# A two-stream Flamingo block on eight cores: keys of attention 0 prepared stream by stream, two of its four masks on ScalarE, new merge orders

## The chip, the cores and the metric

The kernel runs on 8 cores of one Trainium2 chip. Every core works alone on two of the sixteen sequences (128 tokens, 256 channels each), with the same program and the same weights; nothing is exchanged. The two sequences of a core are called stream 0 and stream 1. The metric is the time on the device, in microseconds, of the slowest core. The engines of a core are TensorE (PE: matrix products, written into eight PSUM banks), VectorE (DVE), ScalarE (ACT), GpSimd (POOL) and SyncE (SP, which here only starts transfers). Each engine works through its own instructions in order and waits on semaphores for the others.

## The reference, cut to what matters

```
x = x + tanh(g_xattn[0]) * attention0(layernorm(x), ctx, ctx) @ Wc.T + bc   # 16 heads, 4 key groups of 16 channels
x = x + tanh(g_ffn[0])   * ffn0(layernorm(x))      # silu gate * up, 2 of 4 kept, down; inner size 1024
x = x + tanh(g_xattn[1]) * attention1(layernorm(x), ctx, ctx)               # 32 heads, 8 key groups of 8 channels
x = x + tanh(g_ffn[1])   * moe(layernorm(x))       # 8 experts of 176, top 2 by a router, and a shared one
```

(The bracket of the first line is `tanh(g) * (attention @ Wc.T + bc)`.) Products are taken in a rounded 32-bit format (`float32r`). Where more accuracy is needed an operand is split into a rounded part (hi) and the rest (lo), and both are multiplied.

## The kernel before, in words

Each engine has one generator of steps for each stream, and some generators for work that is done once (keys, weights, constants). A table `ORDER`, one string for each engine, merges them: each character takes the next step of one generator (`0` and `1` are the streams; `k` the keys, `v` the values, `u` the weights of FFN 0, `c` constants, `l` late loads, `m`, `g`, `i`, `r`, `a`, `b` other single ones). So an engine's order is fixed when the program is built, and a step that waits holds up all that stands behind it in its engine's string.

The start of a core is this. The inputs arrive by DMA. DVE takes mean and variance of each stream (L844, L846, L852), POOL the reciprocal root (L361), DVE the normalized queries in hi and lo form (L859, L861, L864), ACT a second copy of hi (L430). PE turns the four parts of the queries into rows (L589, "rows"), into two banks; ACT copies one bank (L433) and DVE the other (L872, the CAST). The context arrives as keys with each channel three times; ACT rounds them (L399), DVE forms hi, hi and lo (L824, `k_split`), and for each key group a masked copy is made that is zero outside the group: four for attention 0 on DVE (L831, `k0`), eight for attention 1 on POOL (L343, `k1`).

Then comes attention 0 for each stream: PE multiplies queries by keys (L628), DVE takes the four maxima (L878), PE turns them (L610) and ACT copies them into the query rows (L442), PE multiplies again with the maximum subtracted (L643), ACT takes the exponential (L452), PE multiplies by the values (L654), ACT copies the result (L455), PE turns it (L570), DVE divides (L886, L892), PE applies Wc (L555), DVE adds to x (L909). `add_bias` (L900) forms `xr = bias * tanh(g) + x` on DVE, once for each stream, from three tiles in SBUF.

Meanwhile ACT rounds the four quarters of the up and gate weights of FFN 0 (L417, `up_hi`) and POOL forms the rest of each (L353, `up_lo`, a subtraction of two tiles in SBUF). FFN 0 begins on PE with L548; after it come its sparsification on DVE, attention 1, the router with its exponential and logarithm on ACT (which need another function table, L392), and the experts.

`idle` (L543) and the loop at L812 multiply zeros, into a bank that the next product overwrites; `IDLE_FIRST` and `IDLE` say how many at which place.

## Time and profile before

| | us |
|---|---|
| median of 3 runs | 105.61 |
| the 3 runs | 103.86, 105.61, 140.24 |
| profiled execution, its time | 104.3 |
| its span, slowest core (7) | 102.8 |
| spans of the 8 cores | 101.0 to 102.8 |

The profiled execution is one run; its span is from the first to the last instruction of core 7, and its time is 1.5 us longer. All rows below are of core 7 unless they say otherwise. In a row of a timeline the first number is the start and the second the time from the start of the first of a group to the end of its last instruction; a bracket at the end says how long the engine was idle before and whose result ended it. `x4` is the number of instructions. Buffer numbers are left out of names there: `k` may be `k0` or `k1`, `xr` the tile of either stream.

### The profile page before, as it was taken

What the parts mean: (1) busy time and instruction counts of PE and PEld (TensorE: products, weight loads), DVE (VectorE), ACT (ScalarE), POOL (GpSimd) and SP (SyncE); (2) the same over time, 40 slices, a digit from 0 to 9 for tenths busy, and PEclk for the clock granted to TensorE, in tenths of its full rate; (3) what the DMA queues carried; (4) which work ended last, traced back from release to release, by engine and by line L of the source; (5) the groups of instructions that cost most, each with busy time, mean ns of one, the idle gap of its engine ahead of it and who ended that gap; (6) DMA issues with size and microseconds to landing.
All of it is one profiled execution on the core that took longest, in us unless ns stands there. A gap on an engine that the chain in (4) does not pass through costs nothing.

```text
span 102.8 us, 1508 instructions; the slowest of 8 cores (101.0 to 102.8 us)
## 1 busy us (share of the span) xinstructions
PE 89.7 (87%) x495; PEld 66.0 (64%) x495; DVE 69.5 (68%) x190; ACT 60.1 (58%) x118; POOL 31.8 (31%) x48
## 2 busy tenths in 40 slices
PE   2996996899899989897997989898896979999990
PEld 2774673446388858685883744543493949999980
DVE  3289999602532999989659999509156387977751
ACT  2324589149973533642343598896659797786510
POOL 1069068863599980000202000000712606000000
PEclk9999999579999999999999999999999999999999
DMA  1979995000000079930000000000099000000002
GB/s 26 281 277 360 184 298 187 6 0 0 0 0 0 3 271 424 439 131 6 0 0 0 0 0 0 0 0 0 6 255 370 10 0 3 0 0 0 6 0 102
DMA packets 4776, 9.37 MB, mean 91 GB/s; under 512 B 272, under 2 KB 3904, under 8 KB 4512
## 3 DMA queue, kind: packets, MB, share of 16 engines
q0 software_dynamic: 1888, 4.87, 15.9%
q1 hardware_dynamic: 2624, 4.14, 14.2%
q10 hardware_dynamic: 256, 0.27, 0.8%
q8 instruction: 4, 0.07, 0.3%
q14 instruction: 4, 0.03, 0.1%
HBM read 6.58 MB, written 0.26 MB: 67 GB/s over the span
## 4 chain that ended last, share of the span: by engine, by line
PE 50%; ACT 22%; DVE 17%; DMA 4%; issue 4%; SPq 0%; DVEq 0%; ACTq 0%
PE bank L548 9%; PE bank L561 9%; ACT pt L452 7%; PE bank L654 7%; ACT L392 5%; PE bank L570 5%; PE bank L555 4%; DMA x<-in_x 4%; PE bank L628 3%; PE bank L589 3%; PE bank L543 3%; PE bank L550 3%; DVE mx L878 3%; DVE xr L900 2%; ACT pt L455 2%
## 5 line engine op out<-in xcount | busy, mean ns | idle before, releaser
L361 POOL TENSOR_TENSOR rs<-ve,neg_half 128x1 f32<-128x1 f32 x8 | 4.7, 588 | 41.9 <-DVE ve L852 41.9
L878 DVE TENSOR_REDUCE mx<-bank 128x4 fp32r<-128x512 f32 x24 | 15.1, 681 | 2.3 <-PE bank L628 2.1
L452 ACT ACTIVATE pt<-bank 128x512 f32<-128x512 f32 x24 | 12.7, 605 | 1.7 <-PE bank L643 1.5
L353 POOL TENSOR_TENSOR up_lo<-staged,up_hi 128x1024 fp32r<-128x1024 f32 x4 | 9.5, 2374 | 6.9 <-ACT up_hi L417 6.9
L543 PE MATMUL bank<-zeros 128*128 128x512 f32 x29 | 11.0, 440 | 0.0
L628 PE MATMUL bank<-k,qt 96*128 96x256 f32 (+1 forms) x32 | 9.7, 374 | 1.1 <-DVE qt L872 0.8
L643 PE MATMUL bank<-qt,k 100*128 100x512 f32 (+1 forms) x24 | 9.2, 442 | 0.7 <-ACT pt L452 0.5
L392 ACT ACT_TABLE_LOAD x6 | 7.7, 1283 | 2.1 <-PEq L1078 2.0
L548 PE MATMUL bank<-w_r,at_hi 128*128 128x352 f32 x32 | 8.2, 338 | 0.7 <-DVE hid L1039 0.7
L654 PE MATMUL bank<-pt,v 128*32 128x512 f32 x48 | 7.3, 681 | 1.1 <-ACT pt L452 1.0
L343 POOL TENSOR_SCALAR k<-k_split,cst 100x256 fp32r<-100x256 f32 x8 | 7.9, 1002 | 0.0
L643 PEld LDWEIGHTS bank<-qt,k 100*128 100x128 f32 (+1 forms) x24 | 4.1, 188 | 5.9 <-ACT pt L452 3.1
L628 PEld LDWEIGHTS bank<-k,qt 96*128 96x128 f32 x32 | 5.6, 198 | 3.5 <-DVE mx L878 1.3
L561 PE MATMUL bank<-w_r,at_lo 128*128 128x352 f32 x32 | 7.7, 323 | 0.0
L506 ACT ACTIVATE pt<-bank,rs 128x176 f32<-128x176 f32 x16 | 6.2, 409 | 2.3 <-PE bank L561 2.0
L548 PE MATMUL bank<-up_hi,at_hi 128*128 128x512 f32 x16 | 6.9, 430 | 0.5 <-ACT at_hi L422 0.5
L570 PE MATMUL bank<-cst,hid 128*128 128x128 f32 x42 | 6.5, 275 | 0.9 <-DVE hid L963 0.9
L555 PE MATMUL bank<-down_f,pt 128*128 128x256 f32 x32 | 7.2, 379 | 0.0
L886 DVE RECIPROCAL rec<-bank 128x16 f32<-128x16 f32 x6 | 1.3, 237 | 8.7 <-PE bank L570 8.7
L812 PE MATMUL bank<-zeros 128*128 128x512 f32 x12 | 5.5, 639 | 1.9 <-DVE zeros L819 1.9
L543 PEld LDWEIGHTS bank<-zeros 128*128 128x128 f32 x29 | 5.7, 209 | 1.5 <-issue 1.0
L555 PEld LDWEIGHTS bank<-down_f,pt 128*128 128x128 f32 x32 | 5.9, 190 | 0.7
(120 smaller groups left out, 195.1 us busy)
## 6 DMA issues: line engine op xcount, KB each, us to landing
w_r<-in_w POOLq DMA_DIRECT2D x1, 3168.0 KB, 10.1
staged<-in_w_up SPq DMA_DIRECT2D x4, 512.0 KB, 8.1
w_r<-in_w POOLq DMA_DIRECT2D x1, 1536.0 KB, 6.6
down_f<-in_w_down SPq DMA_DIRECT2D x2, 512.0 KB, 11.8
x<-in_x SPq DMA_DIRECT2D x2, 128.0 KB, 3.6
wc_f<-in_wc_t SPq DMA_DIRECT2D x1, 256.0 KB, 5.5
out<-x SPq DMA_DIRECT2D x2, 128.0 KB, 1.9
par<-in_params SPq DMA_DIRECT2D x1, 206.0 KB, 4.4
```

Of the source, the lines that this page charges most:

```text
L353: pool.tensor_tensor(up_lo[:, k, cols], up_raw[k][:, cols], up_hi[:, k, cols].bitcast(F32), ALU.subtract)._wait_ge(S["c_up_hi"], 2 * part ...
L392: act.preload_act_table_set(wanted)
L452: act.activation(pt[b][:, g, :], score_bank(b, SLOT_OF[L][SCORES, g])[:, :], ACT.Exp, scale=float(HD[L]) ** -0.5)._wait_ge(q["score"], sco ...
L543: pe.matmul(o[:, :], zeros[:, 0:P], zeros[:, :], start=True, stop=True)
L548: held(pe.matmul(o, a, w_hi[k], start=first and k == 0, stop=False), after if k == 0 else None)
L555: done = held(pe.matmul(o, a[k], w[k], start=first and k == 0, stop=last and k == len(a) - 1), after if k == 0 else None)
L561: done = held(pe.matmul(o, a, w_hi[k], start=False, stop=last and k == len(a_lo) - 1), after if k == 0 else None)
L570: done = held(pe.transpose(o[:, P * k:P * (k + 1)], src(k), ident), after if k == 0 else None)
L628: last = held(pe.matmul(score_bank(b, slot)[:, ng * T * i:ng * T * (i + 1)], qt[b][0:MAX_ROW, t, P * j:P * (j + 1)], k[0:MAX_ROW, ng * t:n ...
L643: pe.matmul(score_bank(b, slot)[:, :], k[rows, g, cols], qt[b][rows, g // ng, :], start=True, stop=True)._wait_ge(*after).then_inc(q["scor ...
L654: last = held(pe.matmul(bk[0][HALF * i:HALF * (i + 1), :], vals[L][:, b, g, :], pt[b][:, g, :], start=four == 0, stop=g >= G - 4, skip_gro ...
L878: dve.tensor_reduce(mx[b][:, t, own * part:own * (part + 1), 0:ng], s, AX.X, ALU.max, negate=True)._wait_ge(q["maxmm"], maxima_before(L) + ...
```

## The change

- `round_keys`: ACT rounds the keys of stream 0 and then those of stream 1, 2 x 128 columns each, instead of all at once.
- `split_keys`: DVE forms `k_split` for each stream apart, and makes the masked copies of the even groups alone, both in one instruction (2 x 128 columns) for each stream. Its semaphore goes up once per stream.
- `mask_odd`, new: ACT makes the masked copies of the odd groups, one instruction for each stream.
- PE waits for both kinds of copy, of its own stream alone.
- `keys_1`: POOL multiplies by the mask and then by 1.0, instead of by the mask alone.
- `IDLE_FIRST` and `IDLE`: 13 zeros instead of 12 at the start, one instead of three before the first rows, others elsewhere.
- `ORDER`: all four strings are new.

```diff
@@ -396,8 +399,19 @@
 
             def round_keys():
                 act.wait_ge(S["ld_key"], 16)
-                act.activation(k_split[:, :, :], k_raw, ACT.Copy)._wait_ge(S["c_ones"], 1).then_inc(S["c_round"], 1)
-                yield
+                for b in range(B):
+                    cols = slice(T * b, T * (b + 1))
+                    held(act.activation(k_split[:, :, cols], k_raw[:, :, cols], ACT.Copy),
+                         (S["c_ones"], 1) if b == 0 else None).then_inc(S["c_round"], 1)
+                    yield
+
+            def mask_odd():
+
+                for b in range(B):
+                    cols = slice(T * b, T * (b + 1))
+                    act.activation(keys[0][:, 1::2, cols], k_split[:, :, cols].bitcast(F32), ACT.Copy,
+                                   scale=masks[0][0:KEY_ROWS, 1:2])._wait_ge(S["c_split"], b + 1).then_inc(S["c_k0_odd"], 1)
+                    yield
 
...
@@ -820,17 +838,17 @@
             dve.memset(k_raw[MAX_ROW:KEY_ROWS, :, :], 1.0).then_inc(S["c_ones"], 1)
 
             def split_keys():
-                dve.wait_ge(S["c_round"], 1)
-                dve.scalar_tensor_tensor(out=k_split[:, :, :], in0=k_raw, scalar=lo_row[0:KEY_ROWS, :],
-                                         in1=k_split[:, :, :].bitcast(F32), op0=ALU.mult, op1=ALU.subtract)._wait_ge(S["ld_const"], 16)\
-                   .then_inc(S["c_split"], 1)
-
-                for g in range(GROUPS[0]):
-                    if g == 0:
-                        dve.wait_ge(S["c_split"], 1)
-                    dve.tensor_scalar(keys[0][:, g, :], k_split[:, g // 2, :].bitcast(F32),
-                                      masks[0][0:KEY_ROWS, g % 2:g % 2 + 1], None, ALU.mult).then_inc(S["c_k0"], 1)
-                yield
+                for b in range(B):
+                    cols = slice(T * b, T * (b + 1))
+                    if b == 0:
+                        dve.wait_ge(S["ld_const"], 16)
+                    dve.scalar_tensor_tensor(out=k_split[:, :, cols], in0=k_raw[:, :, cols], scalar=lo_row[0:KEY_ROWS, :],
+                                             in1=k_split[:, :, cols].bitcast(F32), op0=ALU.mult, op1=ALU.subtract)\
+                       ._wait_ge(S["c_round"], b + 1).then_inc(S["c_split"], 1)
+                    yield
+                    dve.tensor_scalar(keys[0][:, 0::2, cols], k_split[:, :, cols].bitcast(F32), masks[0][0:KEY_ROWS, 0:1], None,
+                                      ALU.mult)._wait_ge(S["c_split"], b + 1).then_inc(S["c_k0_even"], 1)
+                    yield
 
             def split_gate():
                 dve.tensor_tensor(gate_lo, gate_raw, gate_hi.bitcast(F32), ALU.subtract)._wait_ge(S["c_gate_hi"], 1)\
...
-                                            masks[1][0:KEY_ROWS, g % 4:g % 4 + 1], None, ALU.mult),
-                         (S["c_split"], 1) if g == 0 else None).then_inc(S["c_k1"], 1)
+                                            masks[1][0:KEY_ROWS, g % 4:g % 4 + 1], 1.0, ALU.mult, ALU.mult),
+                         (S["c_split"], 2) if g == 0 else None).then_inc(S["c_k1"], 1)
                 yield
 
...
                     if part == 0:
-                        have(S[f"c_k{L}"], ng * (t + 1))
+                        if L == 0:
+                            have(S["c_k0_even"], b + 1)
+                            have(S["c_k0_odd"], b + 1)
+                        else:
+                            have(S["c_k1"], ng * (t + 1))
                         if after:
                             have(*after)
                         idle(b, L, ("query0", "query1")[t], score_bank(b, slot))
...
                 yield
 
-            merge("Act", stream, {"k": round_keys, "g": gates, "i": round_identity, "u": round_weights})
+            merge("Act", stream, {"k": round_keys, "m": mask_odd, "g": gates, "i": round_identity, "u": round_weights})
 
...
 ORDER = {
     "PE": (
-        "010001000100010011101011011010100101001111101000011111000001001001000110101010001010110110111111"
-        "010100011110100000101010111100101000001100111111010111"
...
     (0, 0, 'key1'): 1,
     (0, 0, 'on'): 2,
-    (0, 0, 'query0'): 1,
-    (0, 0, 'rows'): 3,
+    (0, 0, 'query0'): 2,
+    (0, 0, 'rows'): 1,
```

On DVE, at the start of the program. Before, from the end of the statistics to the first maxima of stream 1 (`ht_lo` is the tile of the queries' parts, `_0` and `_1` the streams):

```order
L824 SCALAR_TENSOR_TENSOR k_split<-hid_1,cst,k_split 100x512
L831 TENSOR_SCALAR k0<-k_split,cst 100x256 x4
L859 TENSOR_SCALAR ht_lo_0<-x0_0,mv_0,rs_0 128x256
L861 TENSOR_SCALAR xq_0<-x0_0,mv_0,rs_0 128x256
L852 TENSOR_SCALAR ve_1<-mv_1 128x1
L864 TENSOR_TENSOR ht_lo_0<-xq_0,ht_lo_0 128x256
L900 SCALAR_TENSOR_TENSOR xr_0<-par,tg,x0_0 128x256
L859 TENSOR_SCALAR ht_lo_1<-x0_1,mv_1,rs_1 128x256
L861 TENSOR_SCALAR xq_1<-x0_1,mv_1,rs_1 128x256
L872 CAST qt_0<-bank03 96x512
L864 TENSOR_TENSOR ht_lo_1<-xq_1,ht_lo_1 128x256
L878 TENSOR_REDUCE mx_0<-bank01 128x2x2
```

These twelve rows take stream 0's queries behind all the masking. After, the same place:

```order
L845 SCALAR_TENSOR_TENSOR k_split<-hid_1,cst,k_split 100x2x128
L877 TENSOR_SCALAR ht_lo_0<-x0_0,mv_0,rs_0 128x256
L879 TENSOR_SCALAR xq_0<-x0_0,mv_0,rs_0 128x256
L864 BN_AGGR mv_1<-stat_1 128x2
L849 TENSOR_SCALAR k0<-k_split,cst 100x2x128
L870 TENSOR_SCALAR ve_1<-mv_1 128x1
L882 TENSOR_TENSOR ht_lo_0<-xq_0,ht_lo_0 128x256
L845 SCALAR_TENSOR_TENSOR k_split<-hid_1,cst,k_split 100x2x128
L877 TENSOR_SCALAR ht_lo_1<-x0_1,mv_1,rs_1 128x256
L879 TENSOR_SCALAR xq_1<-x0_1,mv_1,rs_1 128x256
L918 SCALAR_TENSOR_TENSOR xr_0<-par,tg,x0_0 128x256
L882 TENSOR_TENSOR ht_lo_1<-xq_1,ht_lo_1 128x256
```

The first part of the query work of stream 0 (L859, now L877) has moved ahead of all masking, and one mask of four groups' columns has become one of two groups' for stream 0; the second stands behind two maxima. The CAST of stream 0 (L872, now L890) now comes behind the last step of stream 1's queries (L864, now L882).

Further down on DVE, the last three maxima of stream 0 and what follows, before:

```order
L878 TENSOR_REDUCE mx_0<-bank02 128x2x2
L878 TENSOR_REDUCE mx_0<-bank03 128x2x2
L878 TENSOR_REDUCE mx_0<-bank01 128x2x2
L900 SCALAR_TENSOR_TENSOR xr_1<-par,tg,x0_1 128x256
L872 CAST qt_1<-bank13 96x512
```

`add_bias` of stream 1 stands between the maxima of stream 0 and the CAST of stream 1. After, with the CAST of stream 0 and its first maximum in the piece too:

```order
L890 CAST qt_0<-bank03 96x512
L896 TENSOR_REDUCE mx_0<-bank01 128x2x2
L896 TENSOR_REDUCE mx_0<-bank02 128x2x2
L849 TENSOR_SCALAR k0<-k_split,cst 100x2x128
L896 TENSOR_REDUCE mx_0<-bank03 128x2x2
L896 TENSOR_REDUCE mx_0<-bank01 128x2x2
L918 SCALAR_TENSOR_TENSOR xr_1<-par,tg,x0_1 128x256
L890 CAST qt_1<-bank13 96x512
```

The mask for stream 1 stands between the second and third maximum; `add_bias` of stream 1 (L900, now L918) still stands behind the fourth.

On ACT, from the rounding of the identity to the first exponentials. Before:

```order
L403 ACTIVATE ident_r<-cst 128x128
L430 ACTIVATE ht_lo_0<-ht_lo_0 128x256
L408 ACTIVATE tg<-par 128x4
L409 ACTIVATE w13_r<-par 128x2x8
L433 ACTIVATE qt_0<-bank00 96x512
L430 ACTIVATE ht_lo_1<-ht_lo_1 128x256
L433 ACTIVATE qt_1<-bank10 96x512
L417 ACTIVATE up_hi<-staged0 128x1024
L442 ACTIVATE qt_0<-bank00 2x512
L442 ACTIVATE qt_0<-bank02 2x512
L452 ACTIVATE pt_0<-bank03 128x512
```

The first weights are rounded ahead of both copies of maxima. After:

```order
L417 ACTIVATE ident_r<-cst 128x128
L412 ACTIVATE k0<-k_split,cst 100x2x128
L444 ACTIVATE ht_lo_0<-ht_lo_0 128x256
L422 ACTIVATE tg<-par 128x4
L423 ACTIVATE w13_r<-par 128x2x8
L447 ACTIVATE qt_0<-bank00 96x512
L412 ACTIVATE k0<-k_split,cst 100x2x128
L444 ACTIVATE ht_lo_1<-ht_lo_1 128x256
L447 ACTIVATE qt_1<-bank10 96x512
L456 ACTIVATE qt_0<-bank00 2x512
L431 ACTIVATE up_hi<-staged0 128x1024
L456 ACTIVATE qt_0<-bank02 2x512
```

The copy of stream 0's first maxima (L442, now L456) has moved ahead of the first rounding of weights (L417, now L431), and there are two masks more.

On ACT around the router of stream 1. Before:

```order
L501 ACTIVATE pt_0<-bank01,rs_0 128x176
L422 ACTIVATE at_hi_1<-bank10 128x256
L506 ACTIVATE pt_0<-bank02,rs_0 128x176
L506 ACTIVATE pt_0<-bank03,rs_0 128x176
L491 ACTIVATE rt_1<-bank11,rs_1 128x8
L492 ACTIVATE rt_1<-bank11,rs_1 128x8
L392 ACT_TABLE_LOAD
L495 ACTIVATE rt_1<-rt_1 128x8
L458 ACTIVATE ht_hi_0<-bank01 128x256
L498 ACTIVATE rt_1<-rt_1 128x8
L392 ACT_TABLE_LOAD
L506 ACTIVATE pt_0<-bank02,rs_0 128x176
```

`at_hi_1` comes right behind the shared expert's gate of stream 0. After:

```order
L515 ACTIVATE pt_0<-bank01,rs_0 128x176
L520 ACTIVATE pt_0<-bank02,rs_0 128x176
L520 ACTIVATE pt_0<-bank03,rs_0 128x176
L436 ACTIVATE at_hi_1<-bank10 128x256
L472 ACTIVATE ht_hi_0<-bank01 128x256
L520 ACTIVATE pt_0<-bank02,rs_0 128x176
L505 ACTIVATE rt_1<-bank11,rs_1 128x8
L506 ACTIVATE rt_1<-bank11,rs_1 128x8
L395 ACT_TABLE_LOAD
L509 ACTIVATE rt_1<-rt_1 128x8
L512 ACTIVATE rt_1<-rt_1 128x8
L395 ACT_TABLE_LOAD
```

The copy of stream 1's normalized rows (`at_hi_1`) has moved behind two gates of experts of stream 0, and a third gate and the copy `ht_hi_0` ahead of both table loads.

On POOL the first `up_lo` still waits for the first rounding on ACT. The two reciprocal roots of the first layer norm now stand ahead of all constants, the eight masks of attention 1 are spread further (the last stands behind stream 0's third root), and the transfer of `w2` is started ahead of the third roots instead of behind the first of the fourth.

## Rows read from the trace of the kernel before

**Rows 1.** Cores: span in us and mean granted TensorE clock of each.
```profile
core 1: 101.3 us, clock 1.000
...
core 7: 102.8 us, clock 0.983
```

**Rows 2.** Page, second part: TensorE clock granted in 40 slices, in tenths.
```profile
PEclk9999999579999999999999999999999999999999
```

**Rows 3.** Chain of waits, 13 to 20 us, core 7: start us, us, engine and line.
```profile
14.19 2.34 DVE xr L900
```

**Rows 4.** Timeline of VectorE, core 7: start us, us, instruction, shapes, count [idle before].
```profile
5.89 0.74 DVE L824 SCALAR_TENSOR_TENSOR k_split<-hid,cst,k_split 100x512 fp32r<-100x512 f32 x1
6.74 1.42 DVE L831 TENSOR_SCALAR k<-k_split,cst 100x256 fp32r<-100x256 f32 x4
...
8.84 0.51 DVE L864 TENSOR_TENSOR ht_lo<-xq,ht_lo 128x256 fp32r<-128x256 f32 x1
9.26 0.47 DVE L900 SCALAR_TENSOR_TENSOR xr<-par,tg,x 128x256 f32<-128x256 f32 x1
...
11.53 2.74 DVE L878 TENSOR_REDUCE mx<-bank 128x4 fp32r<-128x512 f32 x4
14.19 2.34 DVE L900 SCALAR_TENSOR_TENSOR xr<-par,tg,x 128x256 f32<-128x256 f32 x1
16.45 0.68 DVE L872 CAST qt<-bank 96x512 fp32r<-96x512 f32 x1
```

**Rows 5.** Timeline of ScalarE, core 7, 12 to 23 us.
```profile
12.74 1.05 ACT L417 ACTIVATE up_hi<-staged 128x1024 fp32r<-128x1024 f32 x1
13.81 0.59 ACT L442 ACTIVATE qt<-bank 2x512 fp32r<-2x512 f32 x1
...
15.37 2.07 ACT L452 ACTIVATE pt<-bank 128x512 f32<-128x512 f32 x4
...
21.86 0.60 ACT L455 ACTIVATE pt<-bank 128x512 f32<-128x512 f32 x1 [3.49 <-PE bank L654]
```

**Rows 6.** Timeline of GpSimd, core 7, from the start to 35 us.
```profile
7.52 1.53 POOL L343 TENSOR_SCALAR k<-k_split,cst 100x256 fp32r<-100x256 f32 x1
...
13.87 2.38 POOL L353 TENSOR_TENSOR up_lo<-staged,up_hi 128x1024 fp32r<-128x1024 f32 x1 [3.43 <-ACT up_hi L417]
...
31.21 3.63 POOL L343 TENSOR_SCALAR k<-k_split,cst 100x256 fp32r<-100x256 f32 x4
```

**Rows 7.** Timeline of TensorE, core 7, up to the first product of FFN 0.
```profile
7.13 1.29 PE L543 MATMUL bank<-zeros 128*128 128x512 f32 x3
9.40 0.89 PE L589 MATMUL bank<-ident_r,ht_lo 128*96 128x128 f32 x8 [0.98 <-DVE ht_lo L864]
...
19.86 1.94 PE L654 MATMUL bank<-pt,v 128*32 128x512 f32 x8
...
29.33 0.50 PE L548 MATMUL bank<-up_hi,at_hi 128*128 128x512 f32 x1
```

**Rows 8.** Timeline of core 1, the same stretch.
```profile
16.38 0.67 DVE L872 CAST qt<-bank 96x512 fp32r<-96x512 f32 x1
...
19.16 1.06 PE L654 MATMUL bank<-pt,v 128*32 128x512 f32 x8
...
27.77 0.50 PE L548 MATMUL bank<-up_hi,at_hi 128*128 128x512 f32 x1
```

**Rows 9.** Timeline of VectorE, core 7: the comparison of pairs under a mask.
```profile
34.36 0.41 DVE L934 TENSOR_TENSOR order<-pt 128x256 bf16<-128x256 f32 x1
```

**Rows 10.** Timeline of GpSimd, core 7: eight roots by power.
```profile
80.37 1.65 POOL L376 TENSOR_TENSOR rt<-rt,half 128x8 f32<-128x8 f32 x1 [1.47 <-DVE rt L975]
```

**Rows 11.** Page, fifth part: reciprocal roots by power, one element each.
```profile
L361 POOL TENSOR_TENSOR rs<-ve,neg_half 128x1 f32<-128x1 f32 x8 | 4.7, 588 | 41.9 <-DVE ve L852 41.9
```

**Rows 12.** Timeline of ScalarE, core 7, around the router.
```profile
79.00 0.70 ACT L506 ACTIVATE pt<-bank,rs 128x176 f32<-128x176 f32 x2
...
82.75 1.28 ACT L392 ACT_TABLE_LOAD   x1
```

43 lines of the change are left out of this document (24 added, 19 removed).

## The prediction

> **What bounds the kernel now.** I read the cores first. Core 1 kept its full TensorE clock and ran 101.3 us; core 7, the slowest, had 0.983 on average and ran 102.8 [rows 1]. The page puts core 7's loss into its eighth and ninth slice, 18 to 23 us from the start [rows 2]: there the granted clock falls towards the lower of its two levels (1.2 GHz). Next I compared the same instructions on both cores. The first product of FFN 0 (L548) starts at 29.33 on core 7 and at 27.77 on core 1 [rows 7, 8]. From there to the end both need 73.5 us (102.8 - 29.33, 101.3 - 27.77). So behind L548 the program is rigid, and whatever moves L548 moves the end by the same amount, unless the change touches what comes later.
>
> Then I followed the chain of waits back through the first 29 us. Its largest piece on an engine is DVE's `add_bias` for stream 1 (L900), 2.34 us at 14.19 [rows 3]. The same line took 0.47 for stream 0 [rows 4]. What differs is POOL: its first `up_lo` began at 13.87 and ended at 16.25 [rows 6], and L900, which reads tiles in SBUF, ended 0.28 after it. Behind L900 on DVE stands the CAST of stream 1's rows (16.45), and behind that its maxima. PE, in order, waits for those before it may multiply stream 0's weights by the values (L654, 19.86), and ACT idled 3.49 us for that product [rows 5, 7]. So one blocked addition that nobody needs yet holds both streams. PE, having little to do, then lost its clock: L654 took 1.94 us on core 7 and 1.06 on core 1 [rows 7, 8].
>
> **The start, step by step.** Before, DVE spends 5.89 to 8.16 on `k_split` and four masks, and only then turns to stream 0's queries; the last of these (L864) starts at 8.84 and takes 0.51 [rows 4]. Now only half a `k_split` stands ahead. For 256 columns I take 0.45, between nothing saved against 0.74 and the 0.37 that half would be, near the 0.47 and 0.51 of other operations of that size [rows 4]. The reciprocal root is ready, since `ve_0` no longer waits for stream 1's statistics, and a root takes 0.59 on average [rows 11]. So the queries start near 6.3. L859, L861 and a small step took 0.7 (8.16 to 8.84); one mask of 256 columns (1.42/4 = 0.36) and stream 1's aggregate (about 0.2, my estimate) come in between. L864 then starts at 7.6 and ends at 8.1, against 9.35: 1.25 earlier. PE does not use all of it: its 15 zeros ended at 8.42, each 0.43 [rows 7]; now there are 14, so PE is free at 8.0, and rows start near 8.15 instead of 9.40.
>
> Most of that is given back on DVE, since CAST 0 now stands behind stream 1's queries: second half of the split 0.45, L859 and L861 0.7, L900 0.47, L864 0.5 put CAST 0 at 10.2 and the first maximum at 10.8, against 11.53. Four maxima take 2.74 [rows 4], the second even mask 0.36, so L900 of stream 1 starts at 13.9.
>
> When does POOL's first `up_lo` start? It follows ACT's first rounding by 0.08 (12.74 + 1.05 = 13.79, then 13.87) [rows 5, 6]. That rounding now stands behind ACT's copy of the first maxima, which needs the second maximum (10.8 + 1.37 = 12.2), a turn on PE (four products, half of the 0.89 of eight [rows 7], 0.45) and itself 0.59 [rows 5]: 13.25. The rounding ends at 14.3, `up_lo` begins at 14.4. So L900 goes first, by 0.5 us, and takes 0.47. Both hang on the same maximum, so the margin is 0.5 wherever the start falls; an early or late DMA does not change it.
>
> CAST 1 thus starts at 14.35 instead of 16.45. On core 1, with a full clock, L654 follows CAST 1 by 2.78 (16.38 to 19.16) and L548 follows L654 by 8.61 (27.77) [rows 8]. That would give L654 at 17.1; but it also needs stream 0's four exponentials. They ended at 17.44 (15.37 + 2.07 [rows 5]), and move by only about 0.2, since their second maxima copy still stands behind the rounding. I take L654 at 17.3 and L548 at 25.9, **3.4 earlier** than on core 7: 2.1 by CAST 1, 1.5 by the clock that is not lost (3.41 against 2.78, 9.47 against 8.61), less 0.2 for the exponentials.
>
> **What else is added.** Two masks on ACT, together 512 columns: nothing to 0.6 each by ACT's 0.52 for 512 columns (2.07/4) and 0.59 [rows 5]. They lie beside the queries on DVE, where ACT waited; I take 0. If that cover goes, stream 1's second copy of hi is up to 0.6 late, but its rows on PE wait for CAST 0 at 10.2 anyway. Splitting the rounding of the keys costs ACT one more start, below 0.3, ahead of 6.3: 0. Three more zeros near attention 0, at 0.22 with the full clock (half of the 0.43), lie in waits: 0 to 0.7, taken 0.1. The later starts of w13 and w2 are earlier or alike; 0.
>
> POOL's masks with two multiplications: the trace has only the form with one, 3.63/4 = 0.91 each [rows 6]. POOL waited 3.43 before its first `up_lo`, and follows ACT from there. By the fastest end, a mask costs nothing and nothing is won, since nobody waits for POOL's masks; with x us a mask, POOL's own chain to the last `up_lo` (two masks ahead of the first, two between the others, four subtractions of 2.38, a root 0.6, small steps 0.5, from 9.3) ends at about 20 + 4x. PE needs that result for the second half of its up products, sixteen products of 0.22 to 0.23 behind L548, at 29.6. So 0 for anything up to 2.4 us a mask; doubling, 1.8, is inside.
>
> Here the DVE and POOL overlap again: POOL's first mask now falls at about 9.3 to 10.2, on top of L900 of stream 0 and L864 of stream 1. In the trace DVE's comparison L934, two inputs in SBUF, took 0.41 in the middle of four masks [rows 9, 6], and L864 0.51 at 8.84 under the first mask [rows 4, 6]; neither was held. So I add 0. The Trainium skill (SBUF — State Buffer, Who interferes with whom) says that a DVE instruction with two SBUF inputs contends with any GpSimd instruction that reads SBUF, for its whole length. By that rule CAST 0 would be up to 0.9 later, and L548 about 0.7: 101.7 instead of 101.0. The trace agrees with it for `up_lo` (2.34) and not for these masks.
>
> **Behind L548.** In attention 1 DVE takes a second maximum of stream 0 ahead of stream 1's queries: one stream earlier, the other later by one maximum, 0.69 (2.74/4). DVE is full there, so I take 0, with 0.7 to either side. Around the router ACT does two expert gates (0.70 [rows 12]) ahead of `at_hi_1`, then a gate and a copy, and so starts the last table load, at 82.75 before, 0.7 to 1.0 later; in return a third gate is done before the loads and PE has one expert more (0.64) to work on. Zero, with -0.6 to +1.0.
>
> **The sum.** 102.8 - 3.4 + 0.1 = 99.5 of span; the profiled execution's time is 1.5 above its span: **101.0 us** against its 104.3. The runs shown have 103.86 and 105.61, with 104.3 between them, and the third (140.24) says nothing of the kernel.
>
> **Rivals.** (A) *The clock still falls on some core.* Core 7 lost 1.5 so. For it: eight chances, and the slowest core counts; the program starts with as little work as before. Against: the gap that preceded the fall, PE waiting behind L900, is gone. It gives 102.5. (B) *`up_lo` still goes first.* If the rounding on ACT came out 0.5 earlier against L900, or the maxima of stream 0 later, L900 would start at 14.4 or after and end with POOL at about 17.1; L548 follows by 11.4 + 0.2, at 28.7, time 103.7, with a lost clock 105. Against it is only the margin of 0.5 out of my own sums. (C) *The late orders lose.* The table loads 1.0 later without a return: 102.0; with attention 1's 0.7 too, 102.7. (D) *The masks on POOL fall into a slow path.* This is the case slower than before. POOL's powers cost 1.65 for eight columns and 0.59 for one [rows 10, 11], 0.15 a column, where a mask has 0.0036; software paths on POOL differ forty-fold. From 2.4 us a mask the last `up_lo` makes PE wait, 4 us for each further us; at 3.25 it has eaten the gain of 3.4, and at 4 (36 instead of 29.6) the time is 107.4. Against: a second multiplication by a constant is a plain operation. (E) *The change does not do what it says*, that is, PE's zeros or DMA landings, not DVE, set the start: then CAST 1 moves by less, but L900's collision still goes; 102.
>
> **Chances.** Forecast 0.54 (own range 99.8 to 101.9), A 0.17, B 0.11, C 0.10, D 0.03, E 0.05. The range 99.6 to 102.9 takes in the forecast, A, C and E with the bounds above, and leaves out B and D and the tails. About 2% (2.1 us, so below 102.2 for faster) is what a measurement can tell from no change. Faster: the forecast and half each of A, C and E, whose times straddle 102.2: 0.70. Slower: D and the worst of B, 0.05. The rest, 0.25, is within 2%.
>
> **What would show it.** In the profile after: L900's successor (L918) at 0.47 twice, the second starting before the first `up_lo`; CAST 1 near 14.4, L654 near 17.3 and 1.06 long, L548 near 25.9; every slice of the clock row at 9; from L548 to the end 73.5. It is wrong if the second L900 reads over 1.5, if a POOL mask reads over 2.4, or if the last stretch is over 74.5.

## The result, and the profile after

The change brings the kernel to 101.1 us (median of 4 runs, 100.87 to 101.53), against 104.77 for the kernel before in the runs beside it (median of 4: 103.86, 103.93, 105.61 and 140.24). The ratio is 0.970, with a 95% interval of 0.965 to 0.975: faster, by 3%. The prediction was 101.0, with 99.6 to 102.9. Ratios leave out executions in which the four cores of one die ran over 1% longer than those of the other at a lower clock, or whose time was over 1.5% above the fastest of the same kernel; too few are left for e1, e11 and e14, which have no ratio.

The profiled execution took 100.87 us. Its slowest core is number 5, and all rows of after are of core 5 unless they say otherwise. Cores, with span and mean granted clock (against [rows 1]), and the clock row of core 3's page (against [rows 2]):

```profile
core 3: 99.3 us, clock 1.000
...
core 5: 99.3 us, clock 1.000
core 6: 99.0 us, clock 0.998
core 7: 98.4 us, clock 1.000
```

```profile
PEclk9999999999999999999999999999999999999999
```

No core lost its clock at the start. The timeline of VectorE (against [rows 4]; L882 is the old L864, L918 the old L900, L890 the CAST):

```profile
7.58 0.50 DVE L882 TENSOR_TENSOR ht_lo<-xq,ht_lo 128x256 fp32r<-128x256 f32 x1
...
9.34 0.47 DVE L918 SCALAR_TENSOR_TENSOR xr<-par,tg,x 128x256 f32<-128x256 f32 x1
9.73 0.78 DVE L882 TENSOR_TENSOR ht_lo<-xq,ht_lo 128x256 fp32r<-128x256 f32 x1
10.42 0.68 DVE L890 CAST qt<-bank 96x512 fp32r<-96x512 f32 x1
11.02 1.27 DVE L896 TENSOR_REDUCE mx<-bank 128x4 fp32r<-128x512 f32 x2
...
13.78 0.48 DVE L918 SCALAR_TENSOR_TENSOR xr<-par,tg,x 128x256 f32<-128x256 f32 x1
14.17 0.68 DVE L890 CAST qt<-bank 96x512 fp32r<-96x512 f32 x1
```

`add_bias` of stream 1 (the last L918) now takes 0.48 where it took 2.34. The timeline of GpSimd (against [rows 6]) says why:

```profile
9.54 0.61 POOL L346 TENSOR_SCALAR k<-k_split,cst 100x256 fp32r<-100x256 f32 x1
...
10.59 0.47 POOL L346 TENSOR_SCALAR k<-k_split,cst 100x256 fp32r<-100x256 f32 x1
...
14.68 2.38 POOL L356 TENSOR_TENSOR up_lo<-staged,up_hi 128x1024 fp32r<-128x1024 f32 x1 [3.44 <-ACT up_hi L431]
```

The first `up_lo` begins 0.9 us behind the addition, on all eight cores. The timeline of TensorE (against [rows 7, 8]):

```profile
8.13 0.90 PE L603 MATMUL bank<-ident_r,ht_lo 128*96 128x128 f32 x8 [0.75 <-DVE ht_lo L882]
...
17.35 1.06 PE L672 MATMUL bank<-pt,v 128*32 128x512 f32 x8
...
25.76 0.50 PE L557 MATMUL bank<-up_hi,at_hi 128*128 128x512 f32 x1
```

FFN 0 (L557, the old L548) starts 3.57 us sooner than on the slowest core before, and from there to the end it is 73.54 us (99.3 - 25.76), as it was 73.5. The 3.5 us of span are all won ahead of FFN 0.

The cores of one execution start at different times, since their inputs land at different times. So I measured each stage from DVE's first piece of stream 0's queries (L859, now L877), which I call the anchor. Each number below is a difference of two starts in the timelines of one core, and cores whose clock stayed up agree within 0.05 us.

| from the anchor, us, full clock | CAST 0 | add_bias of stream 1 | CAST 1 | L654 / L672 | L548 / L557 |
|---|---|---|---|---|---|
| before (core 1) | 2.43 | 6.10, takes 2.34 | 8.36 | 11.14 | 19.75 |
| after | 3.88 | 7.24, takes 0.48 | 7.63 | 10.81 | 19.22 |
| e1 (cores 0, 4, 6) | 2.43 | behind, 0.47 | 6.10 | 9.41 | 18.00 |
| e2 | 3.89 | 8.44, takes 2.36 | 7.24 | 12.32 | 20.73 |
| e3 | 3.89 | 7.25 | 7.65 | 10.83 | 19.42 |
| e4 | 3.88 | 7.25 | 7.65 | 10.81 | 19.22 |
| e8 | 3.35 | on POOL | 7.14 | 10.45 | 18.85 |
| e9 | 4.15 | 7.67 | 8.06 | 11.08 | 19.48 |

The anchor itself came at 7.8 to 8.4 us before (core 7: 8.08) and at 5.6 to 6.5 after (core 5: 6.54). In the profiled executions of the kernels below it came at 7.4 to 9.5 where the keys are prepared as before (e1, e11, e12), and at 5.3 to 7.0 where they are prepared as in the change. Below, mean clock is the granted clock of a core averaged over its span.

### The profile page after: what moved, and what is told of

Read it like the earlier page. It is cut to its first block, busy times and chain, and to the rows that moved or that the text cites. A ratio compares the mean times of both kernels' runs of the same rounds, so it can differ in the third digit from the quotient of the medians.

```text
span 99.3 us, 1531 instructions; the slowest of 8 cores (98.4 to 99.3 us)
## 1 busy us (share of the span) xinstructions
PE 87.8 (88%) x505; PEld 67.0 (67%) x505; DVE 67.3 (68%) x189; ACT 61.4 (62%) x121; POOL 29.0 (29%) x48
## 3 DMA queue, kind: packets, MB, share of 16 engines
q1 hardware_dynamic: 2624, 4.14, 13.7%
HBM read 6.58 MB, written 0.26 MB: 69 GB/s over the span
## 4 chain that ended last, share of the span: by engine, by line
PE 58%; ACT 18%; DVE 12%; issue 4%; DMA 4%; POOL 2%; POOLq 0%; DVEq 0%; ACTq 0%
PE bank L557 11%; PE bank L575 10%; PE bank L672 6%; PE bank L584 6%; ACT pt L466 6%; PE bank L564 5%; PE bank L569 4%; PE bank L661 4%; ACT L395 4%; PE bank L559 4%; DMA x<-in_x 4%; PE bank L646 4%; ACT qt L456 2%; POOL rs L364 1%; PE bank L603 1%
## 5 line engine op out<-in xcount | busy, mean ns | idle before, releaser
L564 PE MATMUL bank<-zeros 128*128 128x512 f32 x38 | 13.3, 418 | 0.2 <-DVE mx L896 0.2
L646 PE MATMUL bank<-k,qt 96*128 96x256 f32 (+1 forms) x32 | 9.2, 359 | 1.5 <-DVE qt L890 1.1
L557 PE MATMUL bank<-w_r,at_hi 128*128 128x352 f32 x32 | 8.2, 338 | 1.4 <-DVE hid L1057 1.4
L564 PEld LDWEIGHTS bank<-zeros 128*128 128x128 f32 x38 | 6.8, 189 | 2.5 <-issue 1.9
L557 PE MATMUL bank<-up_hi,at_hi 128*128 128x512 f32 x16 | 6.9, 430 | 0.5 <-ACT at_hi L436 0.5
L830 PE MATMUL bank<-zeros 128*128 128x512 f32 x13 | 5.3, 587 | 1.9 <-DVE zeros L837 1.9
L672 PE MATMUL bank<-pt,v 128*32 128x512 f32 x48 | 6.4, 605 | 0.5 <-ACT pt L466 0.3
L557 PEld LDWEIGHTS bank<-w_r,at_hi 128*128 128x128 f32 x32 | 5.2, 189 | 1.8 <-DVE hid L1057 1.7
L584 PEld LDWEIGHTS bank<-cst,hid 128*128 128x128 f32 x42 | 4.9, 140 | 2.2 <-DVE hid L981 1.8
```

Of the source, the lines that this page charges most:

```text
L557: held(pe.matmul(o, a, w_hi[k], start=first and k == 0, stop=False), after if k == 0 else None)
L564: pe.matmul(o[:, :], zeros[:, 0:P], zeros[:, :], start=True, stop=True)
L584: done = held(pe.transpose(o[:, P * k:P * (k + 1)], src(k), ident), after if k == 0 else None)
L646: last = held(pe.matmul(score_bank(b, slot)[:, ng * T * i:ng * T * (i + 1)], qt[b][0:MAX_ROW, t, P * j:P * (j + 1)], k[0:MAX_ROW, ng * t:n ...
L672: last = held(pe.matmul(bk[0][HALF * i:HALF * (i + 1), :], vals[L][:, b, g, :], pt[b][:, g, :], start=four == 0, stop=g >= G - 4, skip_gro ...
```

## The experiments

All are made from the kernel before or the changed one; two kernels are compared by their own time and by the table above.

**e1: the collision alone.** The kernel before, with nothing else than `add_bias` of stream 1 put behind its fourth maximum.

```diff
                        .then_inc(q["max"], 1)
+                    if L == 0 and b == 1 and m == G - 1:
+                        add_bias(b)
...
-                add_bias(b)
+                if b == 0:
+                    add_bias(b)
```

> The kernel before, with one edit: add_bias of stream 1 (L900) is issued behind the fourth maximum of stream 1 instead of ahead of the CAST; its result is needed only about 6 us later. Theory (collision): L900 was blocked by POOL's first up_lo and held the CAST of stream 1 for 2 us, and TensorE lost its clock in the gap. Then this one move gives nearly the whole gain: CAST near 14.2 instead of 16.45, L654 near 17.5 (now bound by the four exponentials, which end at 17.44), L548 near 26.1, time 101.2 to 101.8, ratio to before 0.97 to 0.98. Rival (key split): the gain comes from the earlier start and the work taken off DVE by the new key preparation; then this gives only the 0.5 us of one addition, time 103.5 to 104, ratio 0.995 to 1.0.

Measured: 103.76 us (6 runs, 103.56 to 104.27), 0.8 below the kernel before in the runs beside it (104.52). The expected 101.2 to 101.8 was missed, and the time fell where the rival had it (103.5 to 104), but not by the rival's mechanism. In the profiled execution CAST 1 comes 2.3 us sooner, and cores 0, 4 and 6, which kept their clock, ran 99.1 to 99.3 us, as long as the changed kernel. From the anchor, L548 comes 1.75 us sooner than before (18.00 against 19.75), more than in the change. The other five fell. The timeline of TensorE on core 3:

```profile
6.89 0.84 PE L543 MATMUL bank<-zeros 128*128 128x512 f32 x3
9.95 1.52 PE L589 MATMUL bank<-ident_r,ht_lo 128*96 128x128 f32 x8 [2.22 <-DVE ht_lo L864]
...
20.15 1.07 PE L654 MATMUL bank<-pt,v 128*32 128x512 f32 x8
```

and on core 0:

```profile
9.16 0.90 PE L589 MATMUL bank<-ident_r,ht_lo 128*96 128x128 f32 x8 [2.19 <-DVE ht_lo L864]
```

The eight first rows took 1.52 on core 3 and 0.90 on core 0, behind the same wait. So here the clock falls towards 1.2 GHz 10 to 12 us from the start, not at the 18 to 23 us where core 7 showed it in [rows 2], and without any blocked `add_bias`. The blocked addition is not the only cause of a fall. The kernel before had both: in its profiled execution cores 0, 3 and 5 fell at about 11 us, ahead of the collision, and cores 2, 6 and 7 at 18 to 19 us, behind it. The clock row of its core 3:

```profile
PEclk9999755999999999999999999999999999999999
```

**e2: the collision put back into the change.** The changed kernel with `add_bias` of stream 1 behind its first maximum.

```diff
                        .then_inc(q["max"], 1)
+                    if L == 0 and b == 1 and m == 0:
+                        add_bias(b)
```

> The changed kernel, with add_bias of stream 1 (L918) issued behind the first maximum of stream 1 instead of ahead of the CAST. It then starts near 14.9, after POOL's first up_lo (14.7 to 17.1). Theory (collision): it is held until about 17.3, takes over 2 us, and the second maximum of stream 1 comes at 17.3 instead of 15.4: L654 near 18.9 instead of 17.35, L548 1.5 later, time 102.6, and up to 104 if TensorE loses its clock in the gap. Rival (key split): moving a 0.5 us addition costs and gains nothing, 101.1.

Measured: 103.7 us (10 runs), ratio to before 0.994 (0.990 to 0.999), as the theory had it (102.6, up to 104 with a lost clock). Timelines of VectorE and GpSimd on core 5:

```profile
15.01 2.36 DVE L920 SCALAR_TENSOR_TENSOR xr<-par,tg,x 128x256 f32<-128x256 f32 x1
```

```profile
14.72 2.37 POOL L356 TENSOR_TENSOR up_lo<-staged,up_hi 128x1024 fp32r<-128x1024 f32 x1 [3.45 <-ACT up_hi L431]
```

The addition starts 0.29 us behind `up_lo` and ends 0.28 behind it (17.37 against 17.09). L557 comes 1.5 later (20.73), and 2.7 to 3.0 later on cores 1, 4 and 2 (21.92, 22.18, 22.21), which lost their clock as well. On core 1 it fell at 11.6 us, ahead of the addition. On cores 2 and 4 it fell at 17.7 and 18.6, where PE had just waited 1.37 and 1.38 us for stream 1's maxima, held up behind the addition. Core 4's wait and its clock row:

```profile
17.85 0.40 PE L624 MATMUL bank<-ident_r,mx 128*2 128x128 f32 x4 [1.38 <-DVE mx L896]
PEclk9999999669999999999999999999999999999999
```

Over all ten executions 29 of 80 cores had a mean clock under 0.985, in the change none of 32. So the gap behind the blocked addition does cost the clock, as the prediction had it; e1 shows only that it is not the sole place. With this one step put back the rest of the change is worth next to nothing.

**e3: the old counts of zeros.** The changed kernel with `IDLE_FIRST` and `IDLE` of before.

> The changed kernel with the number of zero products of the kernel before at every place (12 at the start, 3 before the first rows, and so on). Theory: the clock stayed up because PE no longer waits 1 us behind the blocked addition, not because of the zeros; time 100.9 to 101.4, granted clock 1.0 on nearly all cores. Rival (zeros): the new zeros hold the clock; without them it falls on some cores and the time is 102 to 103.

Measured: 101.7 us (4 runs), ratio 0.975 (0.967 to 0.983), between the theory's 101.4 and the rival's 102. Two effects stand against each other. The new counts of attention 0 win 0.2 (19.22 against 19.42) and hold the clock: in e3 9 of 32 cores (4 executions of 8) had a mean clock of 0.983 or less, in the change none. In the profiled execution the one fall began at 12.0 us, behind a wait of 1.03 ahead of the first rows. The new counts of attention 1 lose 0.4: behind L557 the kernel needs 73.2 with the old ones and 73.6 with the new ones (means over the cores).

**e4: POOL's masks with one multiplication.**

```diff
-                                            masks[1][0:KEY_ROWS, g % 4:g % 4 + 1], 1.0, ALU.mult, ALU.mult),
+                                            masks[1][0:KEY_ROWS, g % 4:g % 4 + 1], None, ALU.mult),
```

> The changed kernel with POOL's masks in the old form with one multiplication. A mask took 0.92 us in that form before and takes 0.47 with two multiplications now. Theory: nobody waits for the masks, so the time is the same, 101.1 within 0.3. Open: L882 of stream 1 took 0.78 under the first mask, against 0.50 for stream 0. If a DVE operation with two SBUF inputs is held by any POOL operation that reads SBUF, L882 is held longer here (about 1.1) and the time is 0.3 higher; if only the quick form holds it, L882 takes 0.50 and the time is 0.2 lower.

Measured: 101.16 us (4 runs), ratio 0.967 (0.961 to 0.974), every stage as in the change. A mask takes 0.92 us alone with one multiplication and 0.47 with two, and that is worth nothing here. DVE's L882 of stream 1 takes 0.78 in both, where stream 0's takes 0.49 to 0.52. So it is held by 0.28 when POOL's first mask starts beside it, for a mask of either length.

**e5: masks seven times as costly.** Ahead of each mask POOL makes six copies of it in a spare tile.

```diff
+                    for again in range(6):
+                        if g == again == 0:
+                            pool.wait_ge(S["c_split"], 2)
+                        pool.tensor_scalar(spare[:, :], k_split[:, g // 4, :].bitcast(F32),
+                                           masks[1][0:KEY_ROWS, g % 4:g % 4 + 1], 1.0, ALU.mult, ALU.mult)\
+                            ._wait_ge(S["c_spare"], 6 * g + again).then_inc(S["c_spare"], 1)
```

> The changed kernel with each of POOL's eight masks done six more times into a spare tile ahead of the real one, so that a mask costs about 3.3 us in place of 0.47 (the output is not touched). By the chain 20 + 4x of my prediction, whose break-even is at 2.4 us a mask, POOL's row of masks for stream 0 (four ahead of its part of keys 1) ends about 3.5 us too late for the scores of attention 1, and the span grows by 2.5 to 4.5 us. Theory 1, masks are off the path by more than 1 us each: that growth and no more. Rival, the masks already bound attention 0 through the shared port or through up_lo: growth of 7 us or more, and already the first maxima come later. Rival, the masks never are on the path: under 1 us.

Measured: 114.82 us (2 runs), 13.7 over the change; far outside 2.5 to 4.5, with a growth as the rival had it. Timelines of GpSimd, VectorE and ScalarE on core 5:

```profile
24.04 4.67 POOL L363 TENSOR_TENSOR up_lo<-staged,up_hi 128x1024 fp32r<-128x1024 f32 x2
...
33.01 2.39 POOL L363 TENSOR_TENSOR up_lo<-staged,up_hi 128x1024 fp32r<-128x1024 f32 x1
35.37 3.99 POOL L350 TENSOR_SCALAR spare<-k_split,cst 100x256 fp32r<-100x256 f32 x6
```

```profile
25.61 3.26 DVE L875 TENSOR_SCALAR xn<-xr,mv 128x256 f32<-128x256 f32 x1
```

```profile
46.67 0.69 ACT L496 ACTIVATE pt<-bank,rs 128x512 f32<-128x512 f32 x1 [6.58 <-POOL rs L371]
```

The sum for POOL's chain held: the last `up_lo` ends at 35.4 us, and 20 + 4x gives 35.2 for x = 3.8, which is what six copies and the mask took together. What it left out is all else in that queue, and what comes to stand beside it. The copies of the values are late behind the masks. The second and third `up_lo` now run back to back beside DVE's L875, which takes 3.26 us (0.35 in the change) and ends 0.16 behind them; L557 is already 4.3 late (23.5 from the anchor). Then the reciprocal root of stream 1 for FFN 0 stands behind two more masks, and ACT waits 6.58 for it. PE, waiting, lost clock too (means of 0.94 to 0.97). Of the rival, one half is not seen: the first maxima come no later (4.21 from the anchor against 4.48). The other half is: attention 0 is late through `up_lo`, by the hold of L875. L889, the L882 of stream 1, even takes 0.51 here, not 0.78, while POOL's first copy takes about 0.5 more than the others: there POOL paid for the meeting, although it had started 0.19 ahead of DVE's instruction, as in the change, where DVE paid.

**e6, e7: the late orders of before.** The changed kernel, with the strings of before for attention 1 (and its zeros) in e6, for router and experts in e7.

> The changed kernel with the orders of the kernel before for attention 1 alone (and its counts of zeros in that part). From the traces, attention 1 took 21.67 us in stream 0 and 23.79 in stream 1 before and 22.02 and 24.29 after, so the new orders cost 0.35 to 0.5 there. Theory (the new orders of attention 1 lose half a microsecond that the orders of router and experts give back): the span to the last add of attention 1 is 0.3 to 0.6 shorter, and the whole 0.2 to 0.6 shorter, 100.5 to 100.9. Rival (the later part follows the arrival of both streams and what is won ahead of it is waited away): attention 1 is 0.3 to 0.6 shorter and the median stays within 0.15 of 101.1.

> The changed kernel with the orders of the kernel before for router and experts alone. From the traces that stretch took 23.35 us before and 22.91 after. Theory (the new order is worth that): the stretch grows by 0.3 to 0.6 and the median to 101.4 to 101.8. Rival (the stretch was shorter because stream 1 came later against stream 0, not by its order): it grows by less than 0.15 and the median stays at 101.1.

Measured: e6 101.47 (4 runs), e7 101.68 (4 runs). From the start of L548 or L557, on cores with a full clock:

| us | xr of stream 0 into attention 1 | its add behind attention 1 | the same, stream 1 | end |
|---|---|---|---|---|
| before | 19.23 | 40.91 | 47.33 | 73.3 to 73.5 |
| after | 19.47 | 41.47 | 48.03 | 73.5 to 73.8 |
| e3 (new orders, old zeros) | 19.46 | 41.13 | 47.69 | 73.2 to 73.3 |
| e6 (old orders and zeros of attention 1) | 19.47 | 41.14 | 48.30 | 73.8 to 73.9 |
| e7 (old orders of router and experts) | 19.47 | 41.47 | 48.03 | 73.9 to 74.0 |

The theory of e6 fell. The 0.34 us that attention 1 of stream 0 loses are the added zeros': e3, with the new orders and the old zeros, has them back. In stream 1 e6 even loses, 48.30 against 47.69. A step of the router for stream 0 stands ahead of DVE's division there, and waits 0.72 us for ACT, since the old strings end at another place than the new ones begin; so e6 measures that joint too. The worth of the orders is better read from e3 against before, which have the same zeros: stream 1's attention ends 0.13 later in e3 once the 0.23 of the first column is taken off, and from there to the end it is 25.5 us instead of 26.1. e7 came out as expected, 0.4 later. The 0.23 us in the first column is one instruction. In the change DVE's L976 takes 0.49 just as POOL starts transfers of the router's weights, where it took 0.28 before, when POOL did that much later. That the one holds the other was not tested apart. Timelines of VectorE and GpSimd after, and of VectorE before:

```profile
34.59 0.49 DVE L976 TENSOR_TENSOR keep<-pt,order 128x256 bf16<-128x256 bf16 x1
```

```profile
34.70 0.54 POOL L327 DMA_DIRECT2D w_r<-in_w  x1
35.28 1.50 POOL L346 TENSOR_SCALAR k<-k_split,cst 100x256 fp32r<-100x256 f32 x1
```

```profile
38.15 0.28 DVE L958 TENSOR_TENSOR keep<-pt,order 128x256 bf16<-128x256 bf16 x1
```

**e11, e12: zeros in the gap of e1.** Both are e1 with more zeros.

```diff
-    (0, 0, 'x'): 2,
+    (0, 0, 'x'): 6,
```

```diff
-    (0, 0, 'rows'): 3,
+    (0, 0, 'rows'): 9,
```

> The kernel before with add_bias of stream 1 behind its fourth maximum, as in e1, and four more products with zeros on PE ahead of the first rows of stream 0 (six in place of two). In e1 PE waited 2.2 to 2.4 us there; a product with zeros takes 0.43 us at the full clock, so four fill about 1.7 us of it. Theory (the collision and the clock make up the whole gain; the clock falls where PE has waited long ahead of its first rows): the granted clock is 0.99 or more on at least 7 of 8 cores where it was 1.0 on 3 of 8 in e1, spans are 99.1 to 99.6 on all, and the median is 100.9 to 101.7, that of the change, with the keys neither split nor masked by stream. Rival (the clock falls for the small work of the whole stretch up to the first maxima, or the kernel before's key split itself costs time): the clock still falls on four or more cores, and the time stays at 103.3 to 104.

> Again e1 (the kernel before with add_bias of stream 1 behind its fourth maximum), with six more products with zeros, nine in place of three, put where PE really waits ahead of the first rows of stream 0; those of e11 came a place later, behind the projections of attention 0, and left the wait of 1.3 to 2.4 us as it was. A product with zeros takes 0.28 us there on cores whose clock is up and 0.43 us where it is not yet, so six fill 1.3 to 2.4 us. Theory (the clock falls because PE stands still ahead of its first rows, so that the second half of the gain is the clock alone): clock 0.99 or more on at least seven cores, spans 99.0 to 99.8, median 100.9 to 101.8. Rival (the clock falls for the loose work that follows, up to the first maxima, whatever stands ahead of it; the change holds it up because its rows start 1.5 us sooner): the clock is under 0.985 on three cores or more, and the median is 103 to 104.

e11 missed its place: 'x' stands behind the projections of attention 0, so PE's wait ahead of the first rows stayed at 1.3 to 2.4 us. It says nothing of the gap, only that four zeros in a place without slack cost 0.94 us, 0.23 each (L548 at 18.94 from the anchor on every core with a full clock, against 18.00 in e1), and not the 0.43 each that I had taken. Its time was 104.83 us. e12 fills the gap. Measured: 102.7 us (4 runs), ratio 0.981 (0.972 to 0.990), between the theory's 100.9 to 101.8 and the rival's 103 to 104. The zeros themselves cost nothing here: L548 stays at 18.0 to 18.15 from the anchor on cores with a full clock. Timeline of TensorE on core 1, which kept its clock and ran 99.0:

```profile
7.06 2.23 PE L524 MATMUL bank<-zeros 128*128 128x512 f32 x9
9.12 0.86 PE L570 MATMUL bank<-ident_r,ht_lo 128*96 128x128 f32 x8
```

and on core 6, which ran 101.7, with its clock row:

```profile
6.14 2.23 PE L524 MATMUL bank<-zeros 128*128 128x512 f32 x9
9.53 0.90 PE L570 MATMUL bank<-ident_r,ht_lo 128*96 128x128 f32 x8 [1.16 <-DVE ht_lo L845]
...
11.78 1.54 PE L570 MATMUL bank<-ident_r,ht_lo 128*96 128x128 f32 x8
PEclk9999855899999999999999999999999999999999
```

On core 6 the zeros began 2.1 us ahead of the anchor (core 1: 0.7) and ran out. In this execution the two cores that still waited over 1.1 us (3 and 6) fell, and the six that waited 0.55 or not at all did not. Counted over all executions of 8 cores, a mean clock under 0.985 was had by

| kernel | cores |
|---|---|
| before (7 executions beside e8) | 46 of 56 |
| before (13 executions beside e1) | 81 of 104 |
| e1 | 28 of 48 |
| e1 with zeros in the wrong place (e11) | 22 of 48 |
| e1 with the gap filled (e12) | 7 of 32 |
| after with the collision put back (e2) | 29 of 80 |
| after without the new zeros (e3) | 9 of 32 |
| after with the odd masks on DVE (e9) | 7 of 32, five of them in the execution of 109.2 us |
| after with old late orders (e6; e7) | 0 of 32; 1 of 32 |
| after; e4; e8 | 0 of 32 each |

So in e1 standing still ahead of the first rows is most of what lets the clock fall. It isn't all, and the wait alone does not sort the cores: cores 0, 4 and 6 of e1 kept their clock behind waits of 1.91 to 2.28, and eight cores of after, e6, e8 and e9 waited 1.17 to 1.49 there and kept theirs through the start (core 3 of after 1.32, core 6 of e6 1.49), where both cores of e12 that waited 1.16 and 1.18 lost it. What else counts stays open.

**e8, e9: who does the small work.** e8 forms `xr = bias * tanh(g) + x` of both streams on POOL, ahead of its first `up_lo`; e9 makes the odd masks on DVE.

```diff
+                pool.tensor_scalar(scaled[:, :], bias, tg[:, 0:1], 1.0, ALU.mult, ALU.mult).then_inc(S["c_scaled"], 1)
+                for b in range(B):
+                    pool.wait_ge(Q[b]["ld_x"], 16)
+                    pool.tensor_tensor(xr[b][:, :], scaled[:, :], x0[b][:, :], ALU.add)._wait_ge(S["c_scaled"], 1).then_inc(Q[b]["xb"], 1)
```

```diff
+                    dve.tensor_scalar(keys[0][:, 1::2, cols], k_split[:, :, cols].bitcast(F32), masks[0][0:KEY_ROWS, 1:2], None,
+                                      ALU.mult).then_inc(S["c_k0_odd"], 1)
```

> The changed kernel with add_bias of both streams on POOL, in its wait of 3.4 us ahead of the first up_lo: one product bias times gate (about 0.5 us, as a mask) and two adds (about 0.6 us each, a quarter of an up_lo of 2.38), 1.7 us in all. DVE is freed of 0.47 us ahead of the second half of the keys of stream 1 and of 0.47 us ahead of the CAST of stream 1. Theory (DVE is what sets attention 0 up to that CAST): the CAST comes 0.8 to 0.95 us sooner, the up-projection 0.4 to 0.7 us sooner, and the median is 100.4 to 100.8. Rival (the exponentials on ACT or PE's own order bound attention 0 by now): the CAST comes as much sooner, the up-projection by less than 0.2 us, and the median stays within 0.2 of 101.1. Slower than 101.3 would mean that the adds on POOL push the first up_lo back or hold DVE's maxima.

> The changed kernel with the odd masks of attention 0 on DVE behind the even ones, in place of ACT: 0.32 to 0.34 us more for DVE in each stream, twice in all, ahead of the last add of each stream's queries. Theory (half of the masks on ACT is worth what it takes off DVE): the first rows of PE come 0.3 us later, the CAST of stream 1 0.5 to 0.7 us later, the up-projection 0.3 to 0.6 later, and the median is 101.4 to 101.9, more where the clock falls. Rival (ACT's 0.5 us for each mask only takes the place of DVE's 0.33 in the same chain of queries): up-projection within 0.15 us, median within 0.2 of 101.1.

e8: 100.57 us (4 runs, 100.22 to 100.99), ratio 0.961 (0.953 to 0.968), the lowest time here, though its interval overlaps that of the change (0.965 to 0.975); what it wins is read from the stages. CAST 1 comes 0.5 sooner (7.14 against 7.63), L557 0.37. Of the 0.94 us taken off DVE the meeting with POOL took half back. Timelines of VectorE and GpSimd, core 7:

```profile
10.72 0.87 DVE L847 TENSOR_SCALAR k<-k_split,cst 100x256 fp32r<-100x256 f32 x1
```

```profile
10.71 1.46 POOL L346 TENSOR_TENSOR xr<-scaled,x 128x256 f32<-128x256 f32 x2
```

The even mask of stream 1 takes 0.87 under POOL's additions, and 0.34 without them. e9: 101.6, 102.34, 103.99 and 109.2 us; the first two give the ratio, 0.974 (0.965 to 0.984). CAST 1 comes 0.43 later and L557 0.26, each a little under what was expected, and less than the 0.66 of two masks, since part of it falls into waits. The odd masks on ACT are worth about 0.3 us. Whether they also hold the clock is not shown: outside the execution of 109.2 us 2 of 24 cores fell.

**e14: the best parts together.** e8 with the zeros of attention 1 as before and those of attention 0 as changed.

> The changed kernel with add_bias on POOL as in e8, and with the counts of zeros of attention 1 (and what follows) as they were before, those of attention 0 as changed. In the trace of e3, where all counts were the old ones, attention 1 of stream 0 ended 41.13 us behind the up-projection's start on every core, against 41.47 in the change, and the kernel 73.17 us behind it against 73.6, but its clock fell on 9 of 32 cores, around 12 us from the start. Theory (the new zeros of attention 0 keep the clock up there, those of attention 1 only take PE time): the clock stays at 0.995 or more on nearly all cores, the kernel ends 73.1 to 73.3 us behind the up-projection's start, and the median is 100.0 to 100.3, against 100.57 in e8. Rival (the zeros of attention 1 also keep the clock up later): cores fall below 0.995 late in the span and the median is 100.5 or more.

Measured: 101.66 us (8 runs), but in each of them two or all four cores of die 0 (cores 0 to 3) had a mean clock of 0.97; in the profiled one the granted clock was 0.81 on all four of them from 37 to 52 us. The kernel before ran lower still on that die in some executions beside it, so this time compares with nothing. On die 1, the clock stayed at 0.996 or more and the spans were 97.5 to 98.9, mean 98.24, against 98.52 for e8 and 99.09 for the change on the same four cores. From L557 to the end it is 73.2 to 73.36. So the theory is borne out on that die. The rival, a fall late in the span, has not been seen there; on die 0 a late fall came. It also came with the added zeros in place, in e7, where the clock was 0.81 on die 1 from 37 to 43 us, so the zeros do not prevent it; whether they shorten it was not tried. That the kernel as a whole runs under 100.5 was not measured.

## Why the prediction came out right, point by point

**The collision: right, in place and size.** DVE's addition starts at 13.78 (13.9 predicted), `up_lo` at 14.68 (14.4), CAST 1 at 14.17 (14.35), L672 at 17.35 and 1.06 long (17.3), L557 at 25.76 (25.9). The margin is 0.9 where the sum had 0.5, because the four maxima and the mask took 2.76 and not 3.1, and ACT's side came 0.3 later. e2 turns the order of the two round, which costs 1.5 us by the held addition and up to 3.0 with the clock lost behind it.

**The start: right to 0.1, but one term was missed.** Queries at 7.58 (7.6), first rows at 8.13 (8.15). CAST 0 came at 10.42, not 10.2. The step that failed is "So I add 0" for DVE beside POOL's masks: L882 took 0.78, held by 0.28. The rule of the Trainium skill (SBUF — State Buffer, Who interferes with whom), that a DVE instruction with two SBUF inputs contends with a GpSimd instruction that reads SBUF, was weighed there and set aside. The trace agrees with it in that L882 is held. The 0.9 worked out for a hold of the whole mask was three times too much: the measured hold lasts neither as long as the mask nor longer for a mask twice as long (e4). One sign that masks and DVE meet stood in [rows 6]: the first mask took 1.53 us beside DVE's work, where one of the later four took 0.91.

**How the parts add up.** From the anchor, moving the addition alone wins 1.75 (e1, cores with a full clock). The change wins 0.53 there, so its other rearrangement lengthens that stretch by 1.2: CAST 0 stands behind stream 1's queries. In return its anchor lies 1.5 sooner on the slowest core (6.54 against 8.08), since only half a split and no mask stand ahead of it. 0.53 and 1.54 make 2.07; the clock gave another 1.5 (from the anchor to L548 it was 21.25 on core 7 before, 19.75 on core 1). That makes the 3.57.

**The clock: right in size, half right in cause.** The step that failed is "Against: the gap that preceded the fall, PE waiting behind L900, is gone": it took the fall on core 7 for the only kind. The gap does cost the clock (e2: 29 of 80 cores, against 0 of 32). But there was a second place, ahead of the first rows, and cores 0, 3 and 5 of the kernel before showed it: the prediction had compared core 7 with core 1 alone. e1 has no gap behind L900 and still fell, on 28 of 48 cores. Of what holds the clock up at that second place, the zeros of attention 0 are shown (e3: 9 of 32 fell without the new counts; e14: none of 32 on die 1 with those of attention 0 alone), and filling the wait ahead of the first rows helps in e1 (e12). Whether the sooner rows or the new start as such also count was not tried apart, and with the masks on ACT (e9) it is not shown. So that no core fell in the change was more than the prediction's argument could promise: with `add_bias` alone moved, the time was 103.76 (e1). That part of the hit is luck.

**Zeros at 0.1, late orders at 0: both mis-sized, and they cancel.** The added zeros of attention 1 cost 0.4 (0.33 in attention 1, 0.1 behind it), and I had priced only those near attention 0, which rather win 0.2. What I take for POOL's moved transfers cost 0.23. The new orders cost 0.1 in attention 1 and win 0.6 from there on (0.4 by e7). Together -0.5 + 0.4 + 0.2, and measured 73.6 against 73.4 (means over the cores). So the 73.5 us behind L548 stayed by a balance, not because nothing happened.

**POOL's masks: right here, wrong beyond.** A mask takes 0.47, and with 0.92 (e4) nothing comes later. The break-even of 2.4 us rested on the `up_lo` chain alone. e5 shows that chain as calculated and a loss four times as large as expected, by what stands behind the masks in POOL's queue.

**The rivals.** A (a clock that still falls) did not happen in 32 cores; e2 and e3 show how near it was. B (`up_lo` first) is e2 to the letter, 103.7 for 103.7 to 105. C, D and E did not come.

## What to carry to other kernels

An addition that nobody needs yet can cost two microseconds when it falls beside a long GpSimd subtraction: look for one form that takes five times as long as its twin, and move it by its neighbours' finishing times. Fix one anchor instruction and tabulate every stage from it on cores with a full clock: differences of 0.05 us become readable that the time itself hides under 0.5. On eight cores the slowest counts, so a thing that happens to one core in four still decides the median.

## What I had not expected of the hardware

- A GpSimd multiplication of 100x256 by a scalar took 0.92 us, and 0.47 us with a second multiplication by 1.0 in the same instruction.
- When DVE and POOL meet on SBUF, either may pay. POOL's mask went from 0.47 to 0.61 and DVE's operation from 0.50 to 0.78 (after); DVE's stayed at 0.51 and POOL's first mask took 0.78 (e8); a mask of POOL took 1.50 at 35.28 (after). Which of the two pays is open; who starts first does not settle it, since POOL was 0.19 ahead both in the change and in e5.
- A DVE instruction with a single tile of data in SBUF, L875, took 3.26 us beside two subtractions of POOL, and 0.35 without them (e5).
- In e1 TensorE's clock fell on 28 of 48 cores. In its profiled execution it fell on five of eight, from 10 to 12 us after the start, behind a PE wait of 1.2 to 2.4 us, and L548 came 0.9 to 2.1 us later for it (18.91 to 20.11 from the anchor against 18.00).
